# A hand-pipelined local attention stack: another order of the work within a step on three engines

## The chip, the cores and the metric

One core of a Trainium2 chip runs the whole program in one launch. The metric is the device time in microseconds (us) of one execution. Before the change: 5640.04, the median of three runs (5634.42 to 5648.54).

The engines are TensorE (PE in the profile; PEld is its weight load), VectorE (DVE), ScalarE (ACT), GpSimd (POOL) and SyncE (SP), which here only issues DMAs. Each runs its own list of instructions in order; they meet by semaphores.

## The reference

The input is one sequence x of 2048 rows of 128 float32 values. Four blocks follow:

```python
x = x + attn_a(layernorm(x))          # full softmax attention, 16 heads of 8
x = x + ffn(layernorm(x))             # the "local stack" below
x = x + attn_b(layernorm(x))          # linear attention
x = x + ffn(layernorm(x))             # the same local stack, same weights
```

The local stack is six layers of local attention and a gated feed-forward net. One attention layer, with x's second half of columns shifted down by one row:

```python
q, k, v = split(shift_tokens(x) @ Wqkv[i])          # each 2048 x 16 heads x 64
q, k = l2norm(q) * q_scale, l2norm(k) * k_scale
q = q*cos*scale + rotate_half(q)*sin*scale          # k with 1/scale
sim = einsum(q, k of own and previous block of 32) * 8, masked
out = softmax(sim) @ v
x = out @ Wo[i] + x
```

The feed-forward part is `x + (a * gelu(gate)) @ W2 + b2` with `a, gate = layernorm(shift_tokens(x)) @ W1 + b1`.

## The kernel before, in words

`block_program` calls `softmax_attention` (names a_...), `local_stack` (f_...), `linear_attention` (b_...), `local_stack` again (g_...) and `add_stack`. The change touches `local_stack` alone, so it acts twice, on six layers each.

**Tiles and steps.** A layer's 2048 rows are 16 tiles t of 128 rows. Each tile has four steps c = 0 to 3, and n = 4t + c counts the steps of a layer, 64 in all. The 16 heads are in two halves of 8, so q and k of a tile make four pieces of 128 x 512: in step c the piece is q for even c and k for odd c, of the first half of the heads for c = 0 and 1, of the second for 2 and 3. The attention of a tile is cut in four groups of four heads as well, one per step.

**The pipeline.** Every engine runs the same function `tile(L, t, q)`, which goes through the four steps and in each issues one part of each stage, the later stages for an older step. With the names the rest of the text uses, and the lines of before:

- qkv(n), TensorE L1169: piece n of x @ Wqkv, into one of two PSUM banks.
- sq(n), ScalarE L987: its squares. ss(n), VectorE L1077: their sums per head.
- sg(n) L924 and rn(n) L927, GpSimd: clamp, and power of -1/2.
- qh(n-1), VectorE L1065: the piece of the step before times rn. qkv(n) waits for qh(n-2), as they share the bank.
- t1 and t2 (n-1), VectorE L1095 and L1097: products with the rotary tables. qr(n-1), GpSimd L932: their sum, the last thing of GpSimd's step.
- qkT(n-2), TensorE L1227: four transposes of qr. The copies to qbd (q, L1013) or kT (k, L1017 and L1019) by ScalarE.
- mask and scores s(n-4), TensorE L1184 and L1187, into one PSUM bank. nmx(n-4), VectorE L1071: row maxima. exp(n-4), ScalarE L1000, four with their sums.
- rd and pn (n-5), VectorE L1085 and L1088: reciprocal, and the product with it.
- pT(n-6), TensorE L1174: four transposes; ScalarE L983 copies them.
- o(n-7), TensorE L1220: the product with v; ScalarE L1026 (aT) copies it.
- v, TensorE L1198, in steps c = 0 and 2; ScalarE L995 (vt) copies it. The transpose of x, TensorE L1158 (in `transpose_x`), in c = 1, and its copy xT, ScalarE L975 (in `put_xT`); they use the bank of v. Wo, TensorE L1204, in c = 3: eight products, two instructions each. y, VectorE L1081, in c = 0: the residual.

The first number of each wait is a semaphore's count: `upto(sem, L, n)` is the count at which step n of layer L is done. A wait stands in the list of its engine, so all that comes behind it waits too.

**The layer.** `layer` issues tiles 0 to 2 straight, tiles 3 to 12 in a hardware loop of two tiles a turn, tiles 13 to 15 straight, and then empties the pipeline (tiles 16 to 18) while the feed-forward part (`group`, blocks of 256 rows) starts. What sets the order within a step is nothing but the order of the `if` blocks in each engine's `tile`.

Of the kernel before, what the change touches and what calls it, by code (L numbers as in the profile page):

```python
# [623 lines left out]
def local_stack(nc, tag, w, consts, xf, xa):  # L624
# [6 lines left out]
    with ExitStack() as ctx:  # L631
# [421 lines left out]
        def _(dve):  # L1053
# [5 lines left out]
            def tile(L, t, q):  # L1059
                for c in range(4):  # L1060
                    n, b = 4 * t + c, c % 2
                    if real(t, c, 1):

                        dve.wait_ge(pl_rn, upto(pl_rn, L, n - 1))
                        dve.tensor_tensor(heads(qh[:, 1 - b, :]), heads(ps_qk[1 - b][:]),  # L1065
                                          rn[:, 1 - b, :].unsqueeze(2).broadcast_to([P, 8, DH]), ALU.mult).then_inc(dv_qh, 1)
# [6 lines left out]
                    if real(t, c, 0):  # L1073
# [16 lines left out]
                    if real(t, c, 1):  # L1090

                        tj, cj = t + (c - 1) // 4, (c - 1) % 4
                        dve.wait_ge(dv_qh, upto(dv_qh, L, n - 1))
                        dve.wait_ge(pl_qr, upto(pl_qr, L, n - 3))
                        dve.tensor_tensor(heads(t1[:, 1 - b, :]), heads(qh[:, 1 - b, :]),  # L1095
                                          rope[:, 2 * KIND[cj], row(tj), :].broadcast_to([P, 8, DH]), ALU.mult)
                        dve.tensor_tensor(split(t2[:, 1 - b, :]), split(qh[:, 1 - b, :])[:, :, ::-1, :],  # L1097
                                          rope[:, 2 * KIND[cj] + 1, row(tj), :].broadcast_to([P, 8, DH]).rearrange(
                                              "p h (a b) -> p h a b", a=2), ALU.mult).then_inc(dv_t2, 1)
# [51 lines left out]
        def _(pe):  # L1151
# [8 lines left out]
            def tile(L, t, q):  # L1160
                known = isinstance(t, int)
                for c in range(4):
# [13 lines left out]
                    if real(t, c, 4):  # L1176
# [13 lines left out]
                    if c == 1 and real(t + 1, 0, 0):  # L1190
                        transpose_x(L, t + 1, 1 - q)
                    if c % 2 == 0 and real(t, c, 0):
                        half = c // 2
                        pe.wait_ge(act_v, upto(act_v, L, 2 * t + half - 1))
                        if half and real(t + 1, 0, 0):
                            pe.wait_ge(act_xT, upto(act_xT, L, t + 1))
                        at = 2 * INNER + 512 * half
                        pe.matmul(ps_v[:], xT[:, q, :], wqkv[:, at:at + 512], start=True, stop=True).then_inc(pe_v, 1)  # L1198
                    if c == 3 and real(t - 2, 0, 0):

                        pe.wait_ge(act_aT, upto(act_aT, L, 4 * t - 5))
                        pe.wait_ge(dv_y, upto(dv_y, L, t - 3))
                        for j in range(PAIRS):
                            last = pe.matmul(ps_y[:, 0:P], aT[:, q, j, :], wo[:, j, :], start=(j == 0), stop=(j == PAIRS - 1))  # L1204
                        last.then_inc(pe_Wo, 1)
# [17 lines left out]
                    if real(t, c, 2):  # L1223
                        pe.wait_ge(pl_qr, upto(pl_qr, L, n - 2))
                        pe.wait_ge(act_qk, upto(act_qk, L, n - 3))
                        for j in range(4):
                            last = pe.transpose(ps_qkT[:, P * j:P * j + P], qr[:, b, P * j:P * j + P], ident[:])  # L1227
                        last.then_inc(pe_qkT, 1)
# [459 lines left out]
```

## Time and profile before

| | us |
|---|---|
| median of three runs (lowest, highest) | 5640.04 (5634.42, 5648.54) |
| the profiled execution's own time | 5640.04 |
| its span in the profile | 5638.2 |
| busy: TensorE, VectorE, ScalarE, GpSimd | 5012.2, 4039.6, 3882.2, 3226.2 |
| mean granted TensorE clock | 0.955 of full speed |
| start of the first layer of f, of g | about 995, about 3410 |

The profile is of one execution. Rows of a timeline give the start, the duration, the engine, the line and operation with its tiles, and in brackets how long the engine had been idle and what released it. Instructions of one group that follow each other are merged in one row (x8: eight of them), and a duration then goes from the first start to the last end. In the profile's names f_bank stands for any of the eight PSUM banks and f_t for t1 and t2. Engines overlap the end of one instruction with the start of the next, so differences between starts tell more than durations.

### The profile page before, as it was taken

What the parts mean: (1) busy time and instruction counts of PE and PEld (TensorE: products, weight loads), DVE (VectorE), ACT (ScalarE), POOL (GpSimd) and SP (SyncE); (2) the same over time, 40 slices, a digit from 0 to 9 for tenths busy, and PEclk for the clock granted to TensorE, in tenths of its full rate; (3) what the DMA queues carried; (4) which work ended last, traced back from release to release, by engine and by line L of the source; (5) the groups of instructions that cost most, each with busy time, mean ns of one, the idle gap of its engine ahead of it and who ended that gap; (6) DMA issues with size and microseconds to landing.
All of it is one profiled execution on the core that took longest, in us unless ns stands there. A gap on an engine that the chain in (4) does not pass through costs nothing. (4 is left out here: it accounts for less than half of the span.)

```text
span 5638.2 us, 135909 instructions
## 1 busy us (share of the span) xinstructions
PE 5012.2 (89%) x38884; PEld 3344.2 (59%) x38884; DVE 4039.6 (72%) x8097; ACT 3882.2 (69%) x12160; POOL 3226.2 (57%) x2878
## 2 busy tenths in 40 slices
PE   5999997898998989989989677989989989899897
PEld 2333332576766766767767454767767767676675
DVE  7888884676776767767777546767767677677675
ACT  1777775785876858858678306858858678587684
POOL 3000000775776757757677307757757677577674
PEclk6999999999999999999999878999999999999998
DMA  0000001222222222222222203222222222222223
GB/s 13 1 2 1 2 1 33 70 50 72 55 60 62 55 73 49 58 69 50 71 56 50 77 8 87 50 72 55 63 60 55 67 56 54 73 51 66 62 50 87
DMA packets 332301, 288.32 MB, mean 51 GB/s; under 512 B 149102, under 2 KB 290708, under 8 KB 329748
## 3 DMA queue, kind: packets, MB, share of 16 engines
q1 hardware_dynamic: 331028, 282.33, 19.5%
q8 instruction: 224, 3.67, 0.3%
q14 instruction: 281, 2.30, 0.1%
q10 hardware_dynamic: 768, 0.02, 0.0%
HBM read 100.81 MB, written 30.41 MB: 23 GB/s over the span
## 5 line engine op out<-in xcount | busy, mean ns | idle before, releaser
L424 DVE TENSOR_REDUCE a_maxima<-a_max 128x1 f32<-128x512 f32 x1024 | 651.9, 686 | 150.0 <-PE a_max L538 144.1
L927 POOL TENSOR_TENSOR f_rn<-f_sg,f_minus_half 128x8 f32<-128x8 f32 x384 | 740.0, 1927 | 32.0
L927 POOL TENSOR_TENSOR g_rn<-g_sg,g_minus_half 128x8 f32<-128x8 f32 x384 | 739.9, 1927 | 32.0
L348 ACT ACTIVATE a_pex<-a_scores 128x512 f32<-128x512 f32 x1024 | 531.8, 607 | 163.1 <-PE a_scores L547 163.1
L1000 ACT ACTIVATE g_ex<-g_bank,g_nmx 128x96 f32<-128x96 f32 x1536 | 503.0, 346 | 88.3 <-DVE g_nmx L1071 88.1
L1000 ACT ACTIVATE f_ex<-f_bank,f_nmx 128x96 f32<-128x96 f32 x1536 | 503.0, 346 | 84.1 <-DVE f_nmx L1071 83.7
L1065 DVE TENSOR_TENSOR g_qh<-g_bank,g_rn 128x512 f32<-128x512 f32 x384 | 265.6, 692 | 340.1 <-POOL g_rn L927 340.1
L1065 DVE TENSOR_TENSOR f_qh<-f_bank,f_rn 128x512 f32<-128x512 f32 x384 | 265.6, 692 | 340.0 <-POOL f_rn L927 340.0
L932 POOL TENSOR_TENSOR f_qr<-f_t 128x512 f32<-128x512 f32 x384 | 485.6, 1265 | 12.7 <-DVE f_t L1097 12.7
L932 POOL TENSOR_TENSOR g_qr<-g_t 128x512 f32<-128x512 f32 x384 | 485.6, 1265 | 12.6 <-DVE g_t L1097 12.6
L1169 PE MATMUL f_bank<-f_wqkv,f_xT 128*128 128x512 f32 x768 | 410.7, 617 | 31.8 <-ACT f_xT L975 24.9
L1169 PE MATMUL g_bank<-g_wqkv,g_xT 128*128 128x512 f32 x768 | 408.6, 615 | 31.5 <-ACT g_xT L975 23.0
L924 POOL TENSOR_SCALAR g_sg<-g_ss 128x8 f32<-128x8 f32 x384 | 192.6, 502 | 400.9 <-DVE g_ss L1077 400.9
L924 POOL TENSOR_SCALAR f_sg<-f_ss 128x8 f32<-128x8 f32 x384 | 190.4, 496 | 404.7 <-DVE f_ss L1077 404.7
L279 POOL COPY a_v_head<-a_v_all 128x128 f32 (+1 forms) x16 | 4.6, 289 | 698.1 <-PE a_sums L556 698.1
L1187 PEld LDWEIGHTS g_bank<-g_kT,g_qbd 128*128 128x128 f32 x3072 | 398.0, 193 | 2.8 <-issue 0.8
L1187 PEld LDWEIGHTS f_bank<-f_kT,f_qbd 128*128 128x128 f32 x3072 | 397.2, 193 | 3.3 <-issue 1.2
L1187 PE MATMUL g_bank<-g_kT,g_qbd 128*128 128x96 f32 x3072 | 398.0, 273 | 0.0
L1187 PE MATMUL f_bank<-f_kT,f_qbd 128*128 128x96 f32 x3072 | 397.1, 272 | 0.0
L538 PE MATMUL a_max<-a_stackT 128*128 128x512 bf16 x1024 | 369.9, 399 | 11.9 <-issue 6.9
L547 PE MATMUL a_scores<-a_stackT 128*128 128x512 bf16 x1024 | 319.7, 383 | 24.8 <-ACT a_pex L348 23.9
L1000 ACT ACTIVATION_READ_ACCUMULATOR f_ex<-f_bank,f_nmx 128x1 f32 x1536 | 323.6, 211 | 0.0
(242 smaller groups left out, 12877.5 us busy)
## 6 DMA issues: line engine op xcount, KB each, us to landing
f_vw<-f_vt SPq DMA_DIRECT2D x96, 384.0 KB, 4.2
g_vw<-g_vt SPq DMA_DIRECT2D x96, 384.0 KB, 4.3
f_vw<-f_vt SPq DMA_DIRECT2D x96, 256.0 KB, 3.6
g_vw<-g_vt SPq DMA_DIRECT2D x96, 256.0 KB, 3.6
f_vw<-f_vt SPq DMA_DIRECT2D x96, 128.0 KB, 2.3
g_vw<-g_vt SPq DMA_DIRECT2D x96, 128.0 KB, 2.3
f_wqkv<-in_f_Wqkv_dram SPq DMA_DIRECT2D x7, 1536.0 KB, 9.5
g_wqkv<-in_f_Wqkv_dram SPq DMA_DIRECT2D x7, 1536.0 KB, 9.2
```

What stands on the lines that cost most here:

```text
L279: pool.tensor_copy(v_head[:, p, :, 0:AD], one(v_all, h)).then_inc(pl_vh, 1)
L348: act.activation(pex[:, kt % 2, i % NG, :], ps_s[i % 3][:], ACT.Exp).then_inc(act_ex, 1)
L424: dve.tensor_reduce(maxima[:, m // 4, m % 4:m % 4 + 1], ps_max[m % 3][:], AX.X, ALU.max).then_inc(dv_max, 1)
L538: pe.matmul(ps_max[m % 3][:], stackT[:, slot, 0, P * (m // 4):P * (m // 4) + P], stackT[:, slot, 1, GQ * (m % 4):GQ * (m % 4) + GQ], start ...
L547: pe.matmul(ps_s[i % 3][:], stackT[:, slot, 1, P * kt:P * kt + P], stackT[:, slot, 0, GQ * g:GQ * g + GQ], start=True, stop=True).then_inc ...
L924: pool.tensor_scalar(sg[:, b, :], ss[:, b, :], 1e-24, None, ALU.max).then_inc(pl_sg, 1)
L927: pool.tensor_tensor(rn[:, b, :], sg[:, b, :], minus_half[:], ALU.pow).then_inc(pl_rn, 1)
L932: pool.tensor_tensor(qr[:, 1 - b, :], t1[:, 1 - b, :], t2[:, 1 - b, :], ALU.add).then_inc(pl_qr, 1)
L1000: last = act.activation(ex[:, b, u, :], ps_s[:, KEYS * u:KEYS * u + KEYS], ACT.Exp, bias=nmx[:, b, u:u + 1], accum_out=sm[:, b, u:u + 1])
L1065: dve.tensor_tensor(heads(qh[:, 1 - b, :]), heads(ps_qk[1 - b][:]), rn[:, 1 - b, :].unsqueeze(2).broadcast_to([P, 8, DH]), ALU.mult).then_ ...
L1169: pe.matmul(ps_qk[b][:], xT[:, q, :], wqkv[:, at:at + 512], start=True, stop=True).then_inc(pe_qkv, 1)
L1187: last = pe.matmul(ps_s[:, KEYS * u:KEYS * u + KEYS], qbd[:, j, blk, :], kT[:, j, BLK * blk:BLK * blk + KEYS], start=False, stop=(u == 3))
```

## The change

Within `tile`, the blocks of three engines are put in another order. The conditions, waits and operations of each block are as before. Order within a step, before and now:

- ScalarE: pT, sq, xT, vt, exp, qbd or kT, aT. Now sq, pT, exp, qbd or kT, aT, vt, xT.
- VectorE: qh, nmx, ss, y, rd and pn, t1 and t2. Now rd and pn, nmx, ss, qh, t1 and t2, y.
- TensorE: qkv, pT, mask and s, transpose of x, v, Wo, o, qkT. Now qkv, pT, mask and s, qkT, o, v, transpose of x, Wo.
- GpSimd and SyncE: unchanged.

The core of the diff, TensorE's qkT and VectorE's qh; the other blocks move in the same way:

```diff
@@ -1187,22 +1187,12 @@
                         last.then_inc(pe_s, 1)
-                    if c == 1 and real(t + 1, 0, 0):
-                        transpose_x(L, t + 1, 1 - q)
-                    if c % 2 == 0 and real(t, c, 0):
-                        half = c // 2
...
+                    if real(t, c, 2):
+                        pe.wait_ge(pl_qr, upto(pl_qr, L, n - 2))
+                        pe.wait_ge(act_qk, upto(act_qk, L, n - 3))
+                        for j in range(4):
+                            last = pe.transpose(ps_qkT[:, P * j:P * j + P], qr[:, b, P * j:P * j + P], ident[:])
+                        last.then_inc(pe_qkT, 1)
...
@@ -1059,26 +1059,6 @@
-                    if real(t, c, 1):
-
-                        dve.wait_ge(pl_rn, upto(pl_rn, L, n - 1))
-                        dve.tensor_tensor(heads(qh[:, 1 - b, :]), heads(ps_qk[1 - b][:]),
-                                          rn[:, 1 - b, :].unsqueeze(2).broadcast_to([P, 8, DH]), ALU.mult).then_inc(dv_qh, 1)
...
+                    if real(t, c, 1):
+
+                        dve.wait_ge(pl_rn, upto(pl_rn, L, n - 1))
+                        dve.tensor_tensor(heads(qh[:, 1 - b, :]), heads(ps_qk[1 - b][:]),
+                                          rn[:, 1 - b, :].unsqueeze(2).broadcast_to([P, 8, DH]), ALU.mult).then_inc(dv_qh, 1)
```

TensorE in the loop over tiles, a step c = 2 and the head of c = 3, before:

```order
L1169 MATMUL f_bank0<-f_wqkv,f_xT 128x512
L1174 MATMUL f_bank4<-f_ident,f_pn 96x128 x4
L1184 MATMUL f_bank5<-f_mask_bf,f_ident_bf 128x384
L1187 MATMUL f_bank5<-f_kT,f_qbd 128x96 x4
L1194 ISA
L1196 ISA
L1198 MATMUL f_bank2<-f_wqkv,f_xT 128x512
L1220 MATMUL f_bank6<-f_pT,f_vw 64x64 x8
L1227 MATMUL f_bank3<-f_ident,f_qr 128x128 x4
L1167 ISA
L1169 MATMUL f_bank1<-f_wqkv,f_xT 128x512
L1174 MATMUL f_bank4<-f_ident,f_pn 96x128 x4
```

And now, where L1194 is qkT, L1210 is o and L1219 is v (ISA and REGISTER_ALU rows are waits and the counts for them):

```order
L1169 MATMUL f_bank0<-f_wqkv,f_xT 128x512
L1174 MATMUL f_bank4<-f_ident,f_pn 96x128 x4
L1184 MATMUL f_bank5<-f_mask_bf,f_ident_bf 128x384
L1187 MATMUL f_bank5<-f_kT,f_qbd 128x96 x4
L1194 MATMUL f_bank3<-f_ident,f_qr 128x128 x4
L1210 MATMUL f_bank6<-f_pT,f_vw 64x64 x8
L1215 ISA
L1217 ISA
L1219 MATMUL f_bank2<-f_wqkv,f_xT 128x512
L1167 ISA
L1169 MATMUL f_bank1<-f_wqkv,f_xT 128x512
L1174 MATMUL f_bank4<-f_ident,f_pn 96x128 x4
```

qkT (from f_qr) has moved ahead of o and v; o now comes before v.

VectorE in the same loop, a step c = 3, before:

```order
L1064 ISA
L1065 TENSOR_TENSOR f_qh<-f_bank,f_rn 128x512
L1071 TENSOR_REDUCE f_nmx<-f_bank 128x4
L1077 TENSOR_REDUCE f_ss<-f_sq 128x8
L1085 RECIPROCAL f_rd<-f_sm 128x4
L1088 TENSOR_TENSOR f_pn<-f_ex,f_rd 128x384
L1095 TENSOR_TENSOR f_t<-f_qh,f_rope 128x512
L1097 TENSOR_TENSOR f_t<-f_qh,f_rope 128x512
```

And now, where L1065 is rd, L1068 is pn, L1074 is nmx, L1080 is ss, L1084 is qh:

```order
L1065 RECIPROCAL f_rd<-f_sm 128x4
L1068 TENSOR_TENSOR f_pn<-f_ex,f_rd 128x384
L1074 TENSOR_REDUCE f_nmx<-f_bank 128x4
L1080 TENSOR_REDUCE f_ss<-f_sq 128x8
L1083 ISA
L1084 TENSOR_TENSOR f_qh<-f_bank,f_rn 128x512
L1091 TENSOR_TENSOR f_t<-f_qh,f_rope 128x512
L1093 TENSOR_TENSOR f_t<-f_qh,f_rope 128x512
```

qh has gone from first to behind ss, and rd and pn from behind ss to first.

ScalarE in the same loop, from vt of step c = 0 to sq of c = 1, before:

```order
L992 ISA
L994 ISA
L995 COPY f_vt<-f_bank 128x512
L1000 ACTIVATE f_ex,f_sm<-f_bank,f_nmx 128x96 x4
L1009 ISA
L1013 COPY f_qbd<-f_bank 64x8x64 x2
L1024 ISA
L1025 REGISTER_ALU
L1026 COPY f_aT<-f_bank 128x256
L981 ISA
L983 COPY f_pT<-f_bank 96x512
L987 ACTIVATE f_sq<-f_bank 128x512
```

And now, where L992 is exp, L1005 qbd, L1018 aT, L1024 vt, L983 sq and L987 pT:

```order
L992 ACTIVATE f_ex,f_sm<-f_bank,f_nmx 128x96 x4
L1001 ISA
L1005 COPY f_qbd<-f_bank 64x8x64 x2
L1016 ISA
L1017 REGISTER_ALU
L1018 COPY f_aT<-f_bank 128x256
L1021 ISA
L1023 ISA
L1024 COPY f_vt<-f_bank 128x512
L983 ACTIVATE f_sq<-f_bank 128x512
L985 ISA
L987 COPY f_pT<-f_bank 96x512
```

vt has gone behind aT, and sq ahead of the copy of pT.

## Rows read from the trace of the kernel before

**Rows 1.** The page: busy time and share of each engine.

```profile
PE 5012.2 (89%) x38884; PEld 3344.2 (59%) x38884; DVE 4039.6 (72%) x8097; ACT 3882.2 (69%) x12160; POOL 3226.2 (57%) x2878
```

**Rows 2.** Windows, four tiles: length, PE, PEld, DVE, ACT, POOL busy, PEclk, DMA share.

```profile
1923.00:1997.60 74.60, 73.11 (x642) 53.55 (x639) 59.23 (x116) 62.28 (x221) 58.33 (x48) 1.00 0.21 53
```

**Rows 3.** Timeline of VectorE: L1065 in the fill, then first and last steady.

```profile
1736.20 0.69 DVE L1065 TENSOR_TENSOR f_qh<-f_bank,f_rn 128x512 f32<-128x512 f32 x1 [2.22 <-POOL f_rn L927]
...
1748.33 0.69 DVE L1065 TENSOR_TENSOR f_qh<-f_bank,f_rn 128x512 f32<-128x512 f32 x1 [1.56 <-POOL f_rn L927]
...
1758.26 0.69 DVE L1065 TENSOR_TENSOR f_qh<-f_bank,f_rn 128x512 f32<-128x512 f32 x1 [0.95 <-POOL f_rn L927]
...
2029.53 0.69 DVE L1065 TENSOR_TENSOR f_qh<-f_bank,f_rn 128x512 f32<-128x512 f32 x1 [0.95 <-POOL f_rn L927]
```

**Rows 4.** Timeline of one step (c = 0), VectorE, then GpSimd.

```profile
2006.26 0.69 DVE L1065 TENSOR_TENSOR f_qh<-f_bank,f_rn 128x512 f32<-128x512 f32 x1 [0.95 <-POOL f_rn L927]
2006.87 0.55 DVE L1071 TENSOR_REDUCE f_nmx<-f_bank 128x4 f32<-128x384 f32 x1
2007.34 0.68 DVE L1077 TENSOR_REDUCE f_ss<-f_sq 128x8 f32<-128x512 f32 x1
2007.93 0.17 DVE L1085 RECIPROCAL f_rd<-f_sm 128x4 f32<-128x4 f32 x1
2008.13 0.56 DVE L1088 TENSOR_TENSOR f_pn<-f_ex,f_rd 128x384 f32<-128x384 f32 x1
2008.61 0.68 DVE L1095 TENSOR_TENSOR f_t<-f_qh,f_rope 128x512 f32<-128x512 f32 x1
2009.21 0.69 DVE L1097 TENSOR_TENSOR f_t<-f_qh,f_rope 128x512 f32<-128x512 f32 x1
2010.85 0.69 DVE L1065 TENSOR_TENSOR f_qh<-f_bank,f_rn 128x512 f32<-128x512 f32 x1 [0.95 <-POOL f_rn L927]
...
2008.21 0.58 POOL L924 TENSOR_SCALAR f_sg<-f_ss 128x8 f32<-128x8 f32 x1 [0.74 <-DVE f_ss L1077]
2008.87 1.94 POOL L927 TENSOR_TENSOR f_rn<-f_sg,f_minus_half 128x8 f32<-128x8 f32 x1
2010.79 1.27 POOL L932 TENSOR_TENSOR f_qr<-f_t 128x512 f32<-128x512 f32 x1
```

**Rows 5.** Timeline of TensorE from Wo through the steps c = 0 and 1.

```profile
2005.91 2.05 PE L1204 MATMUL f_bank<-f_wo,f_aT 128*128 128x128 f32 x16
2007.89 0.69 PE L1220 MATMUL f_bank<-f_pT,f_vw 128*64 128x64 f32 x16
...
2010.30 0.33 PE L1184 MATMUL f_bank<-f_mask_bf,f_ident_bf 128*128 128x384 bf16 x1
...
2011.33 1.05 PE L1198 MATMUL f_bank<-f_wqkv,f_xT 128*128 128x512 f32 x2
2012.31 0.69 PE L1220 MATMUL f_bank<-f_pT,f_vw 128*64 128x64 f32 x16
2012.92 0.66 PE L1227 MATMUL f_bank<-f_ident,f_qr 128*128 128x128 f32 x4
2013.41 1.02 PE L1169 MATMUL f_bank<-f_wqkv,f_xT 128*128 128x512 f32 x2
2014.28 0.60 PE L1174 MATMUL f_bank<-f_ident,f_pn 128*96 128x128 f32 x4
2014.71 0.33 PE L1184 MATMUL f_bank<-f_mask_bf,f_ident_bf 128*128 128x384 bf16 x1
...
2015.96 0.28 PE L1220 MATMUL f_bank<-f_pT,f_vw 128*64 128x64 f32 x2
```

**Rows 6.** Timeline of VectorE in step c = 1.

```profile
2015.94 0.56 DVE L1071 TENSOR_REDUCE f_nmx<-f_bank 128x4 f32<-128x384 f32 x1
```

**Rows 7.** Timeline of GpSimd at the first step of a layer.

```profile
1734.18 0.24 POOL L924 TENSOR_SCALAR f_sg<-f_ss 128x8 f32<-128x8 f32 x1 [10.97 <-DVE f_ss L1077]
1734.50 1.67 POOL L927 TENSOR_TENSOR f_rn<-f_sg,f_minus_half 128x8 f32<-128x8 f32 x1
```

More of the change, by code:

```diff
@@ L979, in tile @@
                     n, b = 4 * t + c, c % 2
+                    if real(t, c, 0):
+                        act.wait_ge(pe_qkv, upto(pe_qkv, L, n))
+                        act.wait_ge(dv_ssq, upto(dv_ssq, L, n - 2))
+                        act.activation(sq[:, b, :], ps_qk[b][:], ACT.Square).then_inc(act_sq, 1)
                     if real(t, c, 6):
@@ L1026, in tile @@
                         act.copy(aT[:, p, 2 * g:2 * g + 2, :], ps_o[:, 0:2 * P].rearrange("p (j q) -> p j q", j=2)).then_inc(act_aT, 1)
+                    if c % 2 == 0 and real(t, c, 0):
+                        half = c // 2
+                        act.wait_ge(pe_v, upto(pe_v, L, 2 * t + half))
+                        act.wait_ge(ld_vw[1 - q], upto(ld_vw[1 - q], L, (t - 1) >> 1, 48))
+                        act.copy(vt[:, q, 512 * half:512 * half + 512], ps_v[:]).then_inc(act_v, 1)
+                    if c == 1 and real(t + 1, 0, 0):
+                        put_xT(L, t + 1, 1 - q)
             def group(L, m, q):
@@ L1061, in tile @@
                     n, b = 4 * t + c, c % 2
[L1062 to L1066 removed]
+                    if real(t, c, 5):
+                        dve.wait_ge(act_exp, upto(act_exp, L, n - 5))
+                        dve.reciprocal(rd[:, 1 - b, :], sm[:, 1 - b, :]).then_inc(dv_rd, 1)
+                        dve.wait_ge(dv_rd, upto(dv_rd, L, n - 5))
+                        dve.wait_ge(pe_pT, upto(pe_pT, L, n - 7))
+                        dve.tensor_tensor(pn[:, 1 - b, :, :], ex[:, 1 - b, :, :],
+                                          rd[:, 1 - b, :].unsqueeze(2).broadcast_to([P, 4, KEYS]), ALU.mult).then_inc(dv_pn, 1)
                     if real(t, c, 4):
@@ L1099, in tile @@
                                               "p h (a b) -> p h a b", a=2), ALU.mult).then_inc(dv_t2, 1)
+                    if c == 0 and real(t - 3, 0, 0):
+                        dve.wait_ge(pe_Wo, upto(pe_Wo, L, t - 3))
+                        dve.wait_ge(ld_r[1 - q], upto(ld_r[1 - q], L, (t - 3) >> 1, 16))
+                        dve.tensor_tensor(xr[:, 1 - q, :], ps_y[:, 0:P], xr[:, 1 - q, :], ALU.add).then_inc(dv_y, 1)
             def row_stats(L, m, q):
@@ L1189, in tile @@
                         last.then_inc(pe_s, 1)
-                    if c == 1 and real(t + 1, 0, 0):
-                        transpose_x(L, t + 1, 1 - q)
[L1192 to L1205, printed above, removed]
+                    if real(t, c, 2):
[4 more added lines that the diff above has]
+                        last.then_inc(pe_qkT, 1)
                     if real(t, c, 7):
@@ L1222, in tile @@
                         last.then_inc(pe_o, 1)
[L1223 to L1228, printed above, removed]
+                    if c % 2 == 0 and real(t, c, 0):
+                        half = c // 2
+                        pe.wait_ge(act_v, upto(act_v, L, 2 * t + half - 1))
+                        if half and real(t + 1, 0, 0):
+                            pe.wait_ge(act_xT, upto(act_xT, L, t + 1))
+                        at = 2 * INNER + 512 * half
+                        pe.matmul(ps_v[:], xT[:, q, :], wqkv[:, at:at + 512], start=True, stop=True).then_inc(pe_v, 1)
+                    if c == 1 and real(t + 1, 0, 0):
+                        transpose_x(L, t + 1, 1 - q)
+                    if c == 3 and real(t - 2, 0, 0):
+                        pe.wait_ge(act_aT, upto(act_aT, L, 4 * t - 5))
+                        pe.wait_ge(dv_y, upto(dv_y, L, t - 3))
+                        for j in range(PAIRS):
+                            last = pe.matmul(ps_y[:, 0:P], aT[:, q, j, :], wo[:, j, :], start=(j == 0), stop=(j == PAIRS - 1))
+                        last.then_inc(pe_Wo, 1)
             def group(L, m, q):
```

19 lines of the change are left out of this document (removed).

## The prediction

> **What bounds the kernel now.** I read the page first: the span, then the busy line. TensorE is busy 89% of the span, VectorE 72%, ScalarE 69%, GpSimd 57% [rows 1]. An average over stages hides which wait counts, so I next took a stretch of four tiles in mid-layer by windows: in 74.60 us TensorE is busy 73.11 at full granted clock, ScalarE 62.28, VectorE 59.23, GpSimd 58.33 [rows 2]. The reader should see two things: TensorE has 2% of idle time there and no other engine is near that, and the DMA share of 0.21 leaves transfers out of it.
>
> Then the period. The normalisation qh (L1065) runs once per step; from the one at 1758.26 to the one at 2029.53 there are 58 steps [rows 3], so 271.27 / 58 = 4.677 us a step, 18.71 us a tile of four steps. Before 1758 the pipeline fills, after 2029 it drains. There are 12 such layers (six in each stack, f and g), each with 14.5 tiles of steady state; everything I forecast comes from these 12 x 14.5 = 174 tiles.
>
> Which loop sets 4.68? The timeline of one step shows VectorE waiting 0.95 for rn at each qh, and GpSimd waiting 0.74 for ss at each sg [rows 4]. The two wait for each other: qh 2006.26, nmx 2006.87, ss 2007.34, sg 2008.21, rn 2008.87, next qh 2010.85: 4.59 us round, with qr outside that loop. TensorE alone, with no wait in it, would need, start to start [rows 5]: qkv 0.87, pT 0.43, mask and scores 1.03, o 0.61, qkT 0.49, in all 3.43, plus x for what comes in only some steps: v 0.98 in c = 0 and 2, Wo 1.98 in c = 3, the transpose of x 0.22 in c = 1 (2014.71 to 2015.96 is 1.25, less 1.03). A tile is 4 x 3.43 + 2 x 0.98 + 1.98 + 0.22 = 17.88. So TensorE's own work is 0.83 below the measured 18.71.
>
> **What the change does.** No instruction is added or removed, only the order within a step, on three engines; GpSimd and the DMA queue keep theirs. Three moves matter.
>
> 1. VectorE: qh(n-1) goes from first to behind ss(n). The 4.59 loop is cut: ss(n) no longer stands behind a qh that waits for rn(n-1). If that were all, the gain would be what lies between 18.71 and the next bound.
>
> 2. ScalarE: sq(n) goes ahead of the copy of pT, and the copies of v and xT go last, so that a wait for TensorE's v no longer holds up exp and the copies behind it. ScalarE has 62.28 busy of 74.60 in four tiles [rows 2], 15.57 a tile; with periods of 18.6 or more it stays outside the bound.
>
> 3. TensorE: qkT(n-2), the transpose of the rotated q or k, goes from last in the step to right behind the scores, ahead of o, v, transpose of x and Wo. It waits for qr(n-2), the last thing GpSimd does in step n-1. In the step c = 0 it stood 2.62 behind the scores' mask (2010.30 to 2012.92) [rows 5]; now it stands 1.03 behind it. All that stands behind it on TensorE waits with it: o, v, Wo and the next step's qkv, pT and scores.
>
> **The new loop, step by step.** Call S(n) the start of the mask matmul of step n.
> - S(n) to nmx: 2014.71 to 2015.94, 1.23 [rows 5, 6].
> - nmx to ss: 0.47 [rows 4]. In the new order ss(n) stands behind nmx(n-4), and nmx waits for TensorE's scores. The squares are there by then: qkv(n) starts 0.87 + 0.43 = 1.30 ahead of S(n) and takes 1.02 [rows 5], sq some 0.6 more.
> - ss to sg: 2007.34 to 2008.21, 0.87 [rows 4].
> - sg: 0.58 before, since it runs into pn, which ends at 2008.69 and sg at 2008.79 [rows 4]. Where nothing is beside it, it takes 0.24 [rows 7]. In the new order it meets qh, which reads PSUM, so 0.24, and rn follows at 0.32 behind sg's start (1734.18 and 1734.50 in rows 7).
> - rn: alone 1.67 [rows 7]. Beside t1 it was 1.94: t1 of [rows 4] ends at 2009.29 and rn at 2010.81, 1.52 later. In the new order t1 starts 1.20 behind ss (0.59 from ss to the next instruction, 0.61 from qh to the next [rows 4]), just as rn starts (0.87 + 0.32 = 1.19). t1 ends at ss + 1.88, so rn at ss + 3.40.
> - qr(n-1) starts at once (1.92 behind rn's start before, 0.02 ahead of its end), so ends at 3.40 - 0.02 + 1.27 = 4.65 behind ss; t2 has ended at 2.49 and covers nothing.
> - qr's end to qkT: 0.05, as between rn's end at 2010.81 and qh at 2010.85 [rows 4].
> Sum from S(n) to qkT(n-1), which is in step n+1: 1.23 + 0.47 + 4.65 + 0.05 = 6.40.
> - qkT to the mask of step n+2: 0.49 + 0.61 + x + 0.87 + 0.43 = 2.40 + x, x being that of step n+1.
>
> One hop of two steps is 8.80 + x. From c = 0 by 2 to 0 the x are those of steps 1 and 3: 17.60 + 0.22 + 1.98 = **19.80 us a tile**. From c = 1 by 3 to 1: 17.60 + 1.96 = 19.56, which runs beside it with 0.24 to spare. Both are over 18.71. I checked that the other waits fit in 19.80: GpSimd's own round (0.32 + 1.92 + 1.27 and a start) is under 4, qkv(n+1) needs qh(n-1), a loop of 1.23 + 0.47 + 0.59 + 0.69 + 0.05 + 1.30 = 4.33, and both are below the 4.5 or more between neighbouring masks.
>
> Stalls that go: TensorE's 0.83 a tile. Stall that comes: 19.80 - 17.88 = 1.92 a tile, at qkT in c = 1 and c = 3.
>
> **The sum.** (19.80 - 18.71) x 14.5 = 15.8 us a layer. In the fill, three steps (1736.20 to 1748.33 in rows 3) take 4.04 each with the old loop of qh, ss, sg, rn; the new one is nearer 3.7, as ss no longer waits: about 1 us less a layer. The drain keeps its chain of scores, max, exp; I count nothing, within 1 us either way. 12 x (15.8 - 1.0) = 178. The profiled execution took 5640.04, 1.8 more than its span and equal to the median of the runs. **5640 + 178 = 5818 us.**
>
> **The port between VectorE and GpSimd, and the bounds.** The trace shows sg held until pn is over, and rn until t1 is over, while t2, starting at 2009.21 with rn still running, takes 0.69 like any other [rows 4]: the hold goes one way, and rn keeps nothing for long. The Trainium skill's page "SBUF — State Buffer", section "Who interferes with whom", has a VectorE instruction with two SBUF inputs and a GpSimd one that reads SBUF exclude each other for the whole of the instruction that came first. For sg and rn the trace agrees (0.58 against 0.24); for t2 it doesn't. That matters, as t1 and rn start within 0.01 of each other in the new order.
> Low end: rn reads first and holds nothing. It ends at ss + 2.86, and qr then waits for pn(n-4), which stands behind t2 and rd: 1.20 + 0.60 + 0.60 + 0.20 + 0.56, over at ss + 3.16. qr ends some 0.35 earlier than in my sum, a hop is 8.45 + x, a tile 19.10: 12 x (5.7 - 1.0) = 56, 5696 us. High end of the main case: each hop 0.25 longer (a wait's latency on each of five hand-overs at 0.05), 20.30 a tile: 12 x (23.1 - 1.0) = 265, 5905 us. I take 19.80, since rows 4 show rn held by a VectorE instruction.
>
> **Rivals.**
> A. Faster: qr is ready when TensorE comes to qkT, because GpSimd, freed of the loop with qh, runs ahead. Then the loop over qkv decides: 4.41 + 4.33 + 4.41 + 5.41 = 18.56 a tile. 12 x (-2.2 - 1.0) = -38: 5602 us. For it: GpSimd is busy only 58.33 of 74.60 and sits idle for ss 0.74 a step. Against it: ss(n) can't come before nmx(n-4), so GpSimd can't run ahead of the scores; qr would have to be 1.2 us shorter on each second step.
> B. Much slower: rn gets the port first and keeps it for the whole of its 1.67. Then t1 starts at ss + 2.86, t2 ends at 4.15, qr at 5.45: hop 9.60 + x, tile 21.40: 12 x (39.0 - 1.0) = 456, 6096 us. For it: the two start within 0.01 of each other, and which reads first is open. Against it: t2 beside rn in rows 4. (By the skill's rule as told above this would be the outcome whenever rn comes first.)
> C. No difference: in the new order the stall falls where TensorE would have waited anyway. Against it: TensorE was idle for only 1.49 in four tiles [rows 2], and the new wait costs 1.9 in each. 5640.
>
> **Chances.** The qr loop at 19.80, with its bounds 19.10 to 20.30: 0.86. A: 0.06. B: 0.04. C: 0.04. About 0.3% is what a measurement of this kernel tells from no change. From these, faster 0.06, same 0.04, slower 0.90. The range 5695 to 5910 us holds the main case; A, B and C lie outside.
>
> **What would show it.** Right: TensorE's L1194 (qkT) waits for GpSimd's qr about 0.8 to 1 us at each second step; VectorE's wait for rn at qh (L1084), 0.95 in a step before [rows 4], is all but gone and its idle time stands at nmx, released by the scores; sg is 0.24 in most steps; TensorE's busy share of a mid-layer stretch falls from 98% to some 90 to 92%; the tile takes 19.6 to 20.1. Wrong: no wait at qkT and a tile under 18.7 (A); t1 or t2 longer than 0.70 (B); rn at 1.67 in most steps (the low end); or a granted clock below 1.0 in mid-layer, for which I count nothing.

## The result, and the profile after

The changed kernel takes 5857.28 us (median of four runs, 5852.81 to 5869.03); the kernel before took 5638.72 beside it (5634.42 to 5648.54). The ratio is 1.0389 [1.0376, 1.04]: 219 us slower. The forecast was 5818 in 5695 to 5910, so sign and range held and the size was 40 us short.

First the page's busy line of the kernel after, which answers to [rows 1], then a window of exactly four of its tiles, which answers to [rows 2] (length, then busy time of PE, PEld, DVE, ACT and POOL, granted clock, DMA share):

```profile
PE 5077.2 (87%) x38884; PEld 3412.5 (58%) x38884; DVE 4411.0 (75%) x8097; ACT 3883.6 (66%) x12160; POOL 2947.4 (50%) x2878
...
1893.18:1973.99 80.81, 75.24 (x647) 55.31 (x645) 68.35 (x116) 62.55 (x221) 52.78 (x49) 1.00 0.20 49
```

The window of [rows 2] is 0.3 short of four tiles, which took 74.9 before; they take 80.81 now. TensorE's work is nearly the same (75.24 against 73.11), so its share falls from 98% to 93%. The busy time of two engines changed though no instruction was added: VectorE is busy 9.12 longer in four tiles, GpSimd 5.55 shorter. The instructions themselves have other durations now.

Where in a layer the time is lost is read from the mask matmul, of which a layer has 64, one a step (that of step n belongs to the scores of step n-4, so they stand in steps 4 to 67). In the third layer, TensorE's timeline before the change has the masks of the steps 4, 11, 63 and 67 at:

```profile
1748.16 0.53 PE L1184 MATMUL f_bank<-f_mask_bf,f_ident_bf 128*128 128x384 bf16 x1
...
1779.89 0.33 PE L1184 MATMUL f_bank<-f_mask_bf,f_ident_bf 128*128 128x384 bf16 x1
...
2023.40 0.33 PE L1184 MATMUL f_bank<-f_mask_bf,f_ident_bf 128*128 128x384 bf16 x1
...
2039.70 0.32 PE L1184 MATMUL f_bank<-f_mask_bf,f_ident_bf 128*128 128x384 bf16 x1 [0.20 <-ACT f_ex L1000]
```

and after it, at the same four steps:

```profile
1774.83 0.33 PE L1184 MATMUL f_bank<-f_mask_bf,f_ident_bf 128*128 128x384 bf16 x1
...
1807.01 0.33 PE L1184 MATMUL f_bank<-f_mask_bf,f_ident_bf 128*128 128x384 bf16 x1
...
2068.77 0.33 PE L1184 MATMUL f_bank<-f_mask_bf,f_ident_bf 128*128 128x384 bf16 x1
...
2084.87 0.32 PE L1184 MATMUL f_bank<-f_mask_bf,f_ident_bf 128*128 128x384 bf16 x1 [0.99 <-ACT f_ex L992]
```

The fill (first pair) went from 31.73 to 32.18. The 13 tiles from the second row to the third went from 243.51 to 261.76, that is from 18.73 to 20.14 a tile. The drain went from 16.30 to 16.10. Nearly all of it is in the steady tiles: 12 layers x 13 tiles x 1.41 = 220, if each layer is like this one.

What TensorE's matmuls wait for, before (waiter, releaser, us in total, times, longest):

```profile
PE g_bank L1227 <- POOL g_qr L932: 45.2, 46, 2.6
PE f_bank L1227 <- POOL f_qr L932: 44.6, 43, 2.6
...
PE g_bank L1169 <- DVE g_qh L1065: 8.5, 6, 1.5
PE f_bank L1169 <- DVE f_qh L1065: 7.0, 6, 1.6
```

and after:

```profile
PE f_bank L1194 <- POOL f_qr L932: 109.9, 241, 1.7
PE g_bank L1194 <- POOL g_qr L932: 106.0, 270, 1.7
PE g_bank L1169 <- DVE g_qh L1084: 61.5, 102, 1.9
PE f_bank L1169 <- DVE f_qh L1084: 61.4, 102, 1.9
```

The forecast had one new wait, qkT for qr. It is there: 215.9 against 89.8, so 126 more, where the forecast's 1.92 in each of 174 tiles would be 334. A second one is nearly as large: qkv (L1169) waits for qh, 122.9 against 15.5, so 107 more.

Now one loop of the pipeline, late in that layer, from the mask of a step c = 1 to that of the next c = 3. It answers to [rows 4] and [rows 5], and rows of several engines are put together by start:

```profile
2038.79 0.33 PE L1184 MATMUL f_bank<-f_mask_bf,f_ident_bf 128*128 128x384 bf16 x1
...
2038.90 1.26 POOL L932 TENSOR_TENSOR f_qr<-f_t 128x512 f32<-128x512 f32 x1
...
2038.99 1.59 DVE L1068 TENSOR_TENSOR f_pn<-f_ex,f_rd 128x384 f32<-128x384 f32 x1
...
2040.50 0.54 DVE L1074 TENSOR_REDUCE f_nmx<-f_bank 128x4 f32<-128x384 f32 x1
...
2040.97 0.67 DVE L1080 TENSOR_REDUCE f_ss<-f_sq 128x8 f32<-128x512 f32 x1
...
2041.56 0.68 DVE L1084 TENSOR_TENSOR f_qh<-f_bank,f_rn 128x512 f32<-128x512 f32 x1
...
2041.83 0.24 POOL L924 TENSOR_SCALAR f_sg<-f_ss 128x8 f32<-128x8 f32 x1 [1.67 <-DVE f_ss L1080]
...
2042.16 1.67 POOL L927 TENSOR_TENSOR f_rn<-f_sg,f_minus_half 128x8 f32<-128x8 f32 x1
2042.27 0.69 DVE L1091 TENSOR_TENSOR f_t<-f_qh,f_rope 128x512 f32<-128x512 f32 x1
...
2042.29 1.12 PE L1169 MATMUL f_bank<-f_wqkv,f_xT 128*128 128x512 f32 x2 [0.54 <-DVE f_qh L1084]
...
2043.69 0.56 DVE L1068 TENSOR_TENSOR f_pn<-f_ex,f_rd 128x384 f32<-128x384 f32 x1
2043.69 0.33 PE L1184 MATMUL f_bank<-f_mask_bf,f_ident_bf 128*128 128x384 bf16 x1
...
2043.79 1.57 POOL L932 TENSOR_TENSOR f_qr<-f_t 128x512 f32<-128x512 f32 x1
...
2045.42 0.66 PE L1194 MATMUL f_bank<-f_ident,f_qr 128*128 128x128 f32 x4 [0.54 <-POOL f_qr L932]
...
2048.88 0.33 PE L1184 MATMUL f_bank<-f_mask_bf,f_ident_bf 128*128 128x384 bf16 x1
```

Two meetings of pn (VectorE) with qr (GpSimd) stand out. At 2038.90 qr starts 0.09 ahead of pn: pn, 0.56 before [rows 4], takes 1.59 and ends 0.42 behind qr's end. So nmx starts 1.71 behind the mask, not 1.23, and with it ss and qh, for which qkv waits; that makes the gap between neighbouring masks 4.90. At 2043.69 pn starts first: now pn takes 0.56 and qr 1.57 instead of 1.27. In between, rn starts 0.11 ahead of t1, and both have their undisturbed durations, 1.67 and 0.69. How often this happens shows in the tile statistics of the whole stack f (count: shortest/median/longest, ns):

```profile
L927 POOL TENSOR_TENSOR f_rn<-f_sg,f_minus_half x384: 1667/1667/2134, 995.1 to 3225.7; 128x8 f32<-128x8 f32 x192
...
L932 POOL TENSOR_TENSOR f_qr<-f_t x384: 1257/1572/1690, 998.9 to 3231.1; 128x512 f32<-128x512 f32 x192
...
L1068 DVE TENSOR_TENSOR f_pn<-f_ex,f_rd x384: 557/559/1689, 1010.0 to 3244.3; 128x384 f32<-128x384 f32 x192
...
L1091 DVE TENSOR_TENSOR f_t<-f_qh,f_rope x384: 691/692/699, 997.5 to 3229.7; 128x512 f32<-128x512 f32 x192
```

t1 never goes over 0.70 and rn has its short time in most steps, but qr has its longer form in over half and pn reaches 1.69. pn's mean is 1.01 us. In the third layer pn is held in 28 of its 64 steps and qr in 33.

### The profile page after: what moved, and what is told of

Read it like the earlier page. It is cut to its first block and busy times, and to the rows that moved or that the text cites. A ratio compares the mean times of both kernels' runs of the same rounds, so it can differ in the third digit from the quotient of the medians.

```text
span 5852.0 us, 136065 instructions
## 1 busy us (share of the span) xinstructions
PE 5077.2 (87%) x38884; PEld 3412.5 (58%) x38884; DVE 4411.0 (75%) x8097; ACT 3883.6 (66%) x12160; POOL 2947.4 (50%) x2878
## 5 line engine op out<-in xcount | busy, mean ns | idle before, releaser
L992 ACT ACTIVATE f_ex<-f_bank,f_nmx 128x96 f32<-128x96 f32 x1536 | 502.8, 339 | 341.8 <-DVE f_nmx L1074 341.6
L992 ACT ACTIVATE g_ex<-g_bank,g_nmx 128x96 f32<-128x96 f32 x1536 | 502.9, 339 | 341.3 <-DVE g_nmx L1074 340.4
L927 POOL TENSOR_TENSOR f_rn<-f_sg,f_minus_half 128x8 f32<-128x8 f32 x384 | 640.6, 1668 | 31.9
L927 POOL TENSOR_TENSOR g_rn<-g_sg,g_minus_half 128x8 f32<-128x8 f32 x384 | 640.1, 1667 | 31.9
L932 POOL TENSOR_TENSOR f_qr<-f_t 128x512 f32<-128x512 f32 x384 | 549.8, 1432 | 14.7 <-DVE f_t L1093 13.1
L932 POOL TENSOR_TENSOR g_qr<-g_t 128x512 f32<-128x512 f32 x384 | 540.2, 1407 | 14.7 <-DVE g_t L1093 13.1
L1169 PE MATMUL g_bank<-g_wqkv,g_xT 128*128 128x512 f32 x768 | 428.0, 640 | 86.0 <-DVE g_qh L1084 61.5
L1169 PE MATMUL f_bank<-f_wqkv,f_xT 128*128 128x512 f32 x768 | 425.2, 636 | 86.4 <-DVE f_qh L1084 61.4
L1068 DVE TENSOR_TENSOR g_pn<-g_ex,g_rd 128x384 f32<-128x384 f32 x384 | 419.3, 1092 | 13.1
L924 POOL TENSOR_SCALAR g_sg<-g_ss 128x8 f32<-128x8 f32 x384 | 93.0, 242 | 657.9 <-DVE g_ss L1080 657.9
L924 POOL TENSOR_SCALAR f_sg<-f_ss 128x8 f32<-128x8 f32 x384 | 93.0, 242 | 632.4 <-DVE f_ss L1080 632.2
L1074 DVE TENSOR_REDUCE f_nmx<-f_bank 128x4 f32<-128x384 f32 x384 | 212.3, 553 | 260.3 <-PE f_bank L1187 260.3
L1068 DVE TENSOR_TENSOR f_pn<-f_ex,f_rd 128x384 f32<-128x384 f32 x384 | 387.9, 1010 | 13.1
L1074 DVE TENSOR_REDUCE g_nmx<-g_bank 128x4 f32<-128x384 f32 x384 | 211.6, 551 | 237.6 <-PE g_bank L1187 237.6
```

What stands on the lines that cost most here:

```text
L924: pool.tensor_scalar(sg[:, b, :], ss[:, b, :], 1e-24, None, ALU.max).then_inc(pl_sg, 1)
L927: pool.tensor_tensor(rn[:, b, :], sg[:, b, :], minus_half[:], ALU.pow).then_inc(pl_rn, 1)
L932: pool.tensor_tensor(qr[:, 1 - b, :], t1[:, 1 - b, :], t2[:, 1 - b, :], ALU.add).then_inc(pl_qr, 1)
L992: last = act.activation(ex[:, b, u, :], ps_s[:, KEYS * u:KEYS * u + KEYS], ACT.Exp, bias=nmx[:, b, u:u + 1], accum_out=sm[:, b, u:u + 1])
L1068: dve.tensor_tensor(pn[:, 1 - b, :, :], ex[:, 1 - b, :, :], rd[:, 1 - b, :].unsqueeze(2).broadcast_to([P, 4, KEYS]), ALU.mult).then_inc(dv ...
L1074: dve.tensor_reduce(nmx[:, b, :], ps_s[:, 0:4 * KEYS].rearrange("p (u c) -> p u c", u=4), AX.X, ALU.max, negate=True).then_inc(dv_max, 1)
```

## The experiments

Two causes were in question once the trace was read: the place of qkT on TensorE, which lets everything behind it wait for qr, and the shared access of pn and qr. A third was that each reordered engine costs something by itself. Each kernel was timed beside the kernel before (5654.33 us beside experiments 1 to 3 and 6, 5640.65 beside 4, 5, 10 and 11, 5649.44 beside 7 to 9 and 12). Orders are given by the names of the blocks in one step. In the kernel before they are TensorE `qkv pT s tx v Wo o qkT`, VectorE `qh nmx ss y pn t`, ScalarE `pTc sq xT vt exp qk aT`; in the kernel after TensorE `qkv pT s qkT o v tx Wo`, VectorE `pn nmx ss qh t y`, ScalarE `sq pTc exp qk aT vt xT`. "Tile" is read as above, over the 13 steady tiles.

**1. qkT last again, the rest as changed.**

```diff
-after, TensorE: qkv pT s qkT o v tx Wo
+                qkv pT s o v tx Wo qkT
```

> The changed kernel with one block put back: qkT is again the last block of TensorE's step (qkv, pT, s, o, v, transpose of x, Wo, qkT). Theory 1 (what costs is that o, v, Wo and the next qkv, pT and scores stand behind a wait for qr): nothing stands behind the wait now, one hop falls from 8.8 + x to about 8.2, under TensorE's own work, and the tile takes 18.6 to 18.8 us: 5600 to 5650 us. Theory 2 (what costs is VectorE's new order, in which pn and qr collide on the port and nmx and ss come late): qkT's place changes little, 5800 us or more.

Measured: 5737.17 us, ratio 1.0143 [1.0126, 1.016], tile 19.45. That is 120 us better than the changed kernel and 83 worse than before, so between the two expectations: the place of qkT is one cause and not the only one. What is left shows at qkv, which waits 118.4 and 121.9 us for qh in the two stacks, and pn still takes 0.99 on average.

**2. qkT behind o.**

```diff
-after, TensorE: qkv pT s qkT o v tx Wo
+                qkv pT s o qkT v tx Wo
```

> The changed kernel with qkT one block later, behind o. Theory 1: each hop is shorter by o's 0.61; at one hop a tile (as the trace of after shows late in a layer) 20.1 falls to about 19.5, at two hops to 18.9: 5680 to 5770 us. Theory 2: within 15 us of 5857.

Measured: 5742.05, ratio 1.0152 [1.0135, 1.0169], tile 19.43. The o block, 0.61 of work, covers most of the wait for qr (42.6 us are left of 215.9 in the two stacks); the end of the step brings nothing more.

**3. TensorE's new order alone.**

```diff
-before, TensorE: qkv pT s tx v Wo o qkT
+                 qkv pT s qkT o v tx Wo
```

> The kernel before with TensorE's new order alone; ScalarE and VectorE as before. Theory 1: qr ends about 4.77 behind ss (sg 0.58, rn 1.94), a hop is about 8.9 + x, a tile 19.9 to 20.1: 5800 to 5870 us. Theory 2: TensorE's order alone costs little: 5640 to 5690 us.

Measured: 6564.08, ratio 1.1605 [1.1586, 1.1625], tile 23.9: a miss by 700 us. From the timeline of that kernel, one step, TensorE and ScalarE:

```profile
1791.25 0.66 PE L1194 MATMUL f_bank<-f_ident,f_qr 128*128 128x128 f32 x4 [0.49 <-POOL f_qr L932]
...
1792.45 1.13 PE L1219 MATMUL f_bank<-f_wqkv,f_xT 128*128 128x512 f32 x2
...
1793.68 0.59 ACT L995 COPY f_vt<-f_bank 128x512 f32<-128x512 f32 x1 [2.84 <-PE f_bank L1219]
...
1795.72 0.32 PE L1184 MATMUL f_bank<-f_mask_bf,f_ident_bf 128*128 128x384 bf16 x1 [0.85 <-ACT f_ex L1000]
```

v (L1219) now stands behind qkT's wait for qr. ScalarE in its old order has vt ahead of exp, so exp waits for v too (2.84 idle; 665.1 us in stack f), and the next mask waits for exp to free the bank. Experiment 5 shows what the same move costs together with ScalarE's.

**4. VectorE's new order alone.**

```diff
-before, VectorE: qh nmx ss y pn t
+                 pn nmx ss qh t y
```

> The kernel before with VectorE's new order alone. Theory 3 (formed from the runs so far: ss and qh behind nmx make each step wait for the scores, S to S at least 4.43, and pn, now beside qr, is held by it and delays nmx by some 0.5 in two steps a tile): like the kernel with qkT last, 19.3 to 19.6 a tile, 5710 to 5770 us. Theory 1 (only qkT's place costs): 5600 to 5650 us.

Measured: 5743.3, ratio 1.0181 [1.0158, 1.0204], tile 19.50, as the theory of the shared access had it. This move alone costs 103 us, and the tile statistics have the same mark as the changed kernel:

```profile
L1068 DVE TENSOR_TENSOR f_pn<-f_ex,f_rd x384: 557/558/1689, 1013.9 to 3194.8; 128x384 f32<-128x384 f32 x192
```

**5. TensorE's and ScalarE's new orders, VectorE's old one.**

```diff
-after, VectorE: pn nmx ss qh t y
+                qh nmx ss y pn t
```

> The new orders of TensorE and ScalarE with VectorE's old one. Theory 1: the chain of mask, nmx, ss, sg, rn, qr and qkT holds with sg at 0.58 and rn at 1.94, 19.9 to 20.1 a tile: 5810 to 5870 us, and the 6564 of TensorE's order alone came from ScalarE, which waited for v ahead of exp. Rival for the 6564: VectorE's old order is what fails with the early qkT, then this kernel stays over 6200 us.

Measured: 5863.71, ratio 1.0391 [1.0369, 1.0414], tile 19.88, the time as expected and the tile just below. pn keeps to 0.56 in every instance here, and yet the time is that of the full change: with the old VectorE order the path to qr contains the long sg and rn of [rows 4] (medians 0.58 and 1.94). The two orders of VectorE are equally slow under an early qkT, for different reasons. That the totals agree to 6 us is chance: the steady tile is 0.26 shorter than with the full change, and the fill of the third layer longer (38.10 against 32.18).

**6. pn with one SBUF operand.** pn compares with a bank of q and k in PSUM in place of multiplying by rd, so the softmax's division is left out; shape, type and place are the same, and only the operation is another besides.

```diff
-dve.tensor_tensor(pn[:, 1 - b, :, :], ex[:, 1 - b, :, :],
-                  rd[:, 1 - b, :].unsqueeze(2).broadcast_to([P, 4, KEYS]), ALU.mult)
+dve.tensor_tensor(pn[:, 1 - b, :, :], ex[:, 1 - b, :, :],
+                  ps_qk[1 - b][:, 0:4 * KEYS].rearrange("p (u c) -> p u c", u=4), ALU.is_gt)
```

> The changed kernel with pn comparing ex with a PSUM bank in place of multiplying by rd (so the softmax's division is left out and the output is not the reference's): the same size and place, but one SBUF input. Port theory: pn takes 0.56 in every step and qr 1.27, nmx comes 1.23 behind the mask in each step, and the tile falls from 20.1 to about 19.1: 5690 to 5730 us. Rival (the collisions fall in time that is waited out anyway, the place of qkT alone sets the period): 5840 to 5860 us.

Measured: 5693.86, ratio 1.0068 [1.0052, 1.0085], tile 19.25. pn takes 0.554 and qr 1.271 in the mean, both undisturbed, and 163 of the 219 us are gone with qkT still early. So the holding itself is shown to cost that much. The time lies inside the range expected.

**7. The same, with qkT last.** The division is left out here too.

```diff
-after, TensorE: qkv pT s qkT o v tx Wo
+                qkv pT s o v tx Wo qkT, and pn as in 6
```

> The changed kernel with both suspected costs taken away: qkT last on TensorE, and pn with one SBUF input (a comparison with a PSUM bank in place of the product with rd, so the softmax's division is left out). If the port and the place of qkT are the whole of the loss, only the loop nmx, ss, qh, qkv, pT, mask at 4.43 is left beside TensorE's own work: 5.36 + 3 x 4.43 = 18.65 a tile, 5625 to 5655 us. If there is a third cost in VectorE's order: 5680 us or more.

Measured: 5609.37, ratio 0.993 [0.9918, 0.9942], tile 18.76: 16 us below the low end of what was expected. With both causes removed the steady tile is that of the kernel before (18.73).

The profiled executions of the two are 27 us apart (5610.8 and 5638.2); the stretches from a layer's first mask to its last make up 9 of these in all twelve layers, and the rest lies outside them, in which instructions was not followed up.

The tile is still 0.45 longer than with ScalarE's order alone (experiment 9), so the new orders have a cost besides these two. Its four gaps between masks are 5.36, 4.57, 4.43 and 4.43: an estimate of the loop nmx, ss, qh, qkv, pT, mask with nothing held is 1.23 + 0.47 + 0.59 + 0.68 + 0.05 + 1.40 = 4.42, so VectorE's new order, with ss and qh behind nmx, is the likely one; no run takes it away by itself.

In tile times, the place of qkT costs 0.69 (20.14 to 19.45), the holding 0.89 (20.14 to 19.25) and both 1.38, so they overlap little in the steady part.

**8. Is pn what held VectorE's old order back?** The kernel before, with the one-operand pn; the division is left out.

```diff
-before, pn: ex * rd
+            ex > (the bank of q and k)
```

> The kernel before with pn as a comparison with a PSUM bank (the softmax's division is left out). sg then meets no two-input instruction and takes 0.24, and the loop of qh, nmx, ss, sg, rn falls from 4.59 to 4.25. If that loop sets the period of before: TensorE's own 17.9 to 18.3 a tile, 5540 to 5600 us. If TensorE and ScalarE set it: 5620 to 5650 us.

Measured: 5634.64, ratio 0.9974 [0.9964, 0.9984], tile 18.75. sg falls from 0.50 to 0.26 in the mean and rn from 1.93 to 1.73, so the loop of qh, ss, sg, rn that the prediction put at 4.59 had slack to give, and the tile did not move. VectorE's idle time moved from qh, which waits for rn (340.0 to 163.6 us in stack f), to nmx, which waits for the scores (40.1 to 171.9). That loop followed the period of the kernel before; it did not set it.

**9. ScalarE's new order alone.**

```diff
-before, ScalarE: pTc sq xT vt exp qk aT
+                 sq pTc exp qk aT vt xT
```

> The kernel before with ScalarE's new order alone. By the prediction's own step (vt no longer ahead of exp): the loop of VectorE and GpSimd at 4.59 and TensorE's work are left, 18.4 to 18.6 a tile, 5590 to 5625 us. Rival: sq was not late and vt ahead of exp cost nothing: within 0.3% of before.

Measured: 5581.73 (5576.65 to 5585.02), ratio 0.9883 [0.9869, 0.9897], tile 18.31: 68 us faster than before, 276 faster than the changed kernel, and 8 below the low end of what was expected. Its window of about four tiles:

```profile
1923.00:1997.60 74.60, 73.65 (x659) 55.35 (x657) 60.28 (x118) 64.05 (x224) 60.05 (x50) 1.00 0.21 53
```

TensorE is busy 98.7% of it. In the kernel before, ScalarE's copy of v stood ahead of exp and waited for TensorE's v; here that wait is gone from the steady tiles. ScalarE's waits in stack f (us, times, longest), before and in this run:

```profile
ACT f_vt L995 <- PE f_bank L1198: 180.0, 192, 2.6
...
ACT f_vt L1024 <- PE f_bank L1198: 7.1, 6, 1.2
```

Not all of this is gain, as exp now waits longer for nmx (228.1 against 83.7 in the same stack). With experiment 8 it points to what set 18.73: v on TensorE, vt, exp and the copies of q and k on ScalarE, and the next mask on TensorE, a loop across those two engines. The timeline of the kernel before has one turn of it, late in the third layer:

```profile
2011.33 1.05 PE L1198 MATMUL f_bank<-f_wqkv,f_xT 128*128 128x512 f32 x2
...
2012.49 0.59 ACT L995 COPY f_vt<-f_bank 128x512 f32<-128x512 f32 x1 [0.91 <-PE f_bank L1198]
...
2018.28 0.58 ACT L1019 COPY f_kT<-f_bank 128x512 f32<-128x512 f32 x1
...
2018.92 0.34 PE L1184 MATMUL f_bank<-f_mask_bf,f_ident_bf 128*128 128x384 bf16 x1
...
2019.96 1.05 PE L1198 MATMUL f_bank<-f_wqkv,f_xT 128*128 128x512 f32 x2
```

From vt to kT ScalarE works without a recorded wait, the mask starts 0.06 behind kT's end, and the next v follows: 8.63 for two steps. ScalarE's three moves were not taken one by one; vt's is the one whose wait vanished. The gain also hangs on the other engines: in experiment 1 ScalarE has the same new order, beside VectorE's, and the kernel takes 5737, close to the 5743 of VectorE's order without it.

**10. A mended order.** ScalarE's new order, qkT last, and on VectorE qh first and pn late, so that pn meets no qr.

```diff
-after, TensorE: qkv pT s qkT o v tx Wo; VectorE: pn nmx ss qh t y
+                qkv pT s o v tx Wo qkT;          qh ss nmx pn t y
```

> ScalarE as changed, TensorE as changed but qkT last, VectorE in a third order: qh, ss, nmx, rd and pn, t1 and t2, y. ss no longer stands behind nmx, and pn falls between sg and qr, which starts only after t2. Theory 3: no collision at the port, no loop through the scores, TensorE bound with one wait for kT in c = 2: 18.3 a tile, 5560 to 5600 us. Rival (some other loop near 18.7 bounds, as the kernel before has one): 5630 us or more.

Measured: 5722.74, ratio 1.0144 [1.0121, 1.0167], tile 19.23. A miss: pn never exceeds 0.561, as intended, but another chain takes over. From the timeline of that kernel, three engines:

```profile
1914.69 0.28 PE L1187 MATMUL f_bank<-f_kT,f_qbd 128*128 128x96 f32 x1
1914.76 0.62 ACT L983 ACTIVATE f_sq<-f_bank 128x512 f32<-128x512 f32 x1
1915.41 0.69 DVE L1071 TENSOR_REDUCE f_ss<-f_sq 128x8 f32<-128x512 f32 x1 [1.46 <-ACT f_sq L983]
1916.02 0.55 DVE L1076 TENSOR_REDUCE f_nmx<-f_bank 128x4 f32<-128x384 f32 x1
...
1916.60 0.34 ACT L992 ACTIVATE f_ex<-f_bank,f_nmx 128x96 f32<-128x96 f32 x1 [0.76 <-DVE f_nmx L1076]
...
1918.85 0.34 PE L1184 MATMUL f_bank<-f_mask_bf,f_ident_bf 128*128 128x384 bf16 x1 [0.92 <-ACT f_kT L1011]
```

The scores are over by 1914.97, but nmx stands behind ss, which waits 1.46 for ScalarE's squares; exp, kT and the next mask follow late.

**11. The same VectorE order, with qkT early.**

```diff
-after, VectorE: pn nmx ss qh t y
+                qh ss nmx pn t y
```

> The changed kernel with VectorE's third order alone (qh, ss, nmx, rd and pn, t1 and t2, y); qkT stays early on TensorE. Theory 3: the chain to qr starts at sq and not at the scores, so qr ends about 6.1 behind qkv's start and qkT is wanted 6.0 to 7.8 behind it: at most 0.3 of wait a tile, 18.3 to 18.7 a tile, 5570 to 5640 us. Theory 1 (a wait in front of all of TensorE's work is what costs): 5750 us or more.

Measured: 5712.91, ratio 1.0123 [1.01, 1.0146], tile 19.13. This is a miss too. The mask waits for kT here nearly as long as in 10 (182.4 and 193.5 us in the two stacks), so the same reason is likely. The pair answers one question, though: the early qkT costs nothing here (5712.91 against 5722.74). A likely reason is that the squares, and not qr, come last. The price of a place in the order depends on what else is late.

**12. The residual add y ahead of the scores' maximum.** The idea was that y, which in one step of four pushes pn behind qr's start, decides who is first.

```diff
-after, VectorE: pn nmx ss qh t y
+                pn y nmx ss qh t
```

> The changed kernel with one block of VectorE moved: y stands behind pn (pn, y, nmx, ss, qh, t1 and t2) and no longer pushes the next step's pn behind the start of qr. Port theory: the chain starts where y makes pn of c = 1 come 0.09 late, so pn is 0.56 in every step, nmx comes 1.23 behind the mask, and the tile falls from 20.1 to 19.4 to 19.6: 5725 to 5775 us. Rival (pn and qr meet in any case): 5840 us or more.

Measured: 5812.44, ratio 1.0293 [1.028, 1.0307], tile 19.85. Between the expectations: 45 us are back, pn's mean falls from 1.01 to 0.92, but pn is still held in 21 of the 64 steps of the third layer, against 28. y shifts some of the meetings and is not the cause of the others.

## Why the prediction held, and where its steps failed

**Right:** the sign; that a new stall stands at qkT, which waits for qr; that sg is 0.24; that the wait for rn at qh is gone (no idle time before L1084) and VectorE's idle time stands at nmx instead (260.3 and 237.6 us for the scores in the two stacks); that the clock plays no part (1.00 in mid-layer). The bound at the low end named rn's behaviour correctly: at 1.67, holding nothing. But the prediction had listed just this, rn at 1.67 in most steps, under what would show it wrong, and the tile of that bound, 19.10, did not come with it. Rival B, by which t1 would wait for rn, is refuted by t1's longest 0.699. Of the other signs, the wait at qkT was to be 0.8 to 1 at each second step and is 0.23 to 0.66, in five of eight steps in mid-layer; TensorE's share was to be 90 to 92% and is 93%; the tile was to be 19.6 to 20.1 and is 20.14.

**Failed: "the hold goes one way".** This step was drawn from t2 beside rn and carried over to qr, where it does not hold. Term by term, S(n) to qkT in the loop above is 6.63 against the 6.40 of the sum: nmx comes 1.71 behind the mask, not 1.23 (+0.48, pn held by qr); rn's start to qr's start is 1.63, not 2.19 (-0.56, rn not held by t1); qr takes 1.57, not 1.27 (+0.30, held by pn). That errors of one origin cancelled down to 0.23 (the rest is rounding in the hand-overs) is luck. The rule of the Trainium skill's page "SBUF — State Buffer", section "Who interferes with whom", weighed in the prediction, agrees with the trace for pn and qr in both directions (whichever is first delays the other to behind its end). It does not for rn and t1, where both ran at their own durations 0.11 apart, and there the measurement decides.

**Failed: "a loop of 4.33" beside it has room.** The wait of qkv(n+1) for qh(n-1) was counted with the undisturbed nmx, and with 1.30 from qkv to the mask where the trace has 1.40. With nothing held it is 4.42; with the held pn it closes at 1.71 + 0.47 + 0.59 + 0.68 + 0.05 + 1.40 = 4.90, and nearly half of the added waiting (107 of 233 us) stands there.

**Failed: two hops of qkT a tile.** Late in the layer only the one from c = 1 to c = 3 is bound by qr (10.09, of which 3.46 lie from qkT to the mask; the sum had 9.78). The other half is TensorE's order with little waiting, 5.36 + 4.43 = 9.79. So a tile is 19.88 there, and that this is close to the 19.80 of the sum is luck again. The wait at qkT is 0.23 + 0.54 = 0.77 a tile there, not 1.92. Over the whole steady stretch it is 20.14: earlier in the layer two tiles show the gaps 5.36, 4.57, 4.98, 4.90, 5.81, 4.57, 4.90 and 5.30 between masks, 40.4 in all.

**Mis-sized:** the number of steady tiles was taken as 14.5 and is nearer 13, at +1.41 instead of +1.09 each: 18.3 us a layer, not 15.8. A gain of 1.0 in the fill was not there (+0.45).

**Wrong, without harm to the number:** the account of what bound the kernel before. The 4.59 loop of VectorE and GpSimd was near the period and was taken for its cause; experiment 8 shows it was not. The loop that experiments 8 and 9 point to, over v, vt and exp, was in reach: the prediction noted that ScalarE's move keeps v's wait off exp, and gave it no price because ScalarE's busy share leaves it "outside the bound". Alone it is worth 68 us, the only one of the three engines' new orders that helps by itself. VectorE's alone costs 103. TensorE's costs 910 alone; the pair of TensorE's and ScalarE's costs 223.

## What to carry to other kernels

Where engines run hand-written orders, price each engine's move by itself and in pairs, since the sum hides both the good one and the bad ones: here one of three gave 1.2%, and the package lost 3.9%. A loop whose length is near the period is a candidate for the bound and no proof; take one of its terms away and see whether the period moves. Where an instruction that waits should stand on the busiest engine depends on what comes last: one block later was worth 115 us for qkT in experiment 2, and its early place cost nothing in experiment 11. For two-input SBUF instructions on VectorE and GpSimd one should work out when they start against each other, not only how long they are.

## What the runs showed of the hardware

A two-input VectorE instruction on SBUF (pn, 128x384) that starts 0.09 us behind GpSimd's 128x512 add takes 1.59 instead of 0.56, and the add takes 1.57 instead of 1.26 where it starts 0.10 behind pn. With one of pn's operands in PSUM neither is lengthened (0.554 and 1.271 in the mean of a run). GpSimd's 128x8 rn, though it runs for 1.67, does not lengthen VectorE's two-input t1 (128x512) that starts 0.11 behind it: t1's longest is 0.699. In the other direction rn does wait: it takes 1.94 beside t1 in [rows 4] and 1.67 alone. What matters for VectorE seems to be how much GpSimd reads and not how long it runs, but no run here varied that, so it stays open.
